# Layer boundaries of a four-layer kernel: group 7 centred late, input on two queues, folding inside the norm, shorter norms

### Which function is being tuned?

```python
def _gn(v, G=32, eps=1e-05):                  # per channel, over all positions
    m = jnp.mean(g, axis=(1, 2, 4), keepdims=True)
    s = jnp.var(g, axis=(1, 2, 4), keepdims=True)
    return ((g - m) / jnp.sqrt(s + eps)).reshape(v.shape)

def _L1_conv_ref(z, mask, norm_in_w, norm_in_b, wp, wg, norm_out_w, norm_out_b, w_out, w_gate):
    h = _layernorm(z, norm_in_w, norm_in_b)   # per position, over 32 channels
    p = jnp.einsum('bijd,ed->bije', h, wp)
    g = jax.nn.sigmoid(jnp.einsum('bijd,ed->bije', h, wg))
    ab = p * g * mask[..., None]
    a, b = jnp.split(ab, 2, axis=-1)
    x = jnp.einsum('bikd,bjkd->bijd', a, b)
    x = _layernorm(x, norm_out_w, norm_out_b)
    out = jnp.einsum('bijd,ed->bije', x, w_out)
    return out * jax.nn.sigmoid(jnp.einsum('bijd,ed->bije', h, w_gate))

x = x + _L0_conv_ref(_gn(x), ...)   # triangle, with biases (n = 0)
x = x + _L1_conv_ref(_gn(x), ...)   # triangle, with a mask (n = 1)
x = x + _L2_conv_ref(_gn(x), ...)   # convolution (CONV = 2)
x = x + _L3_conv_ref(_gn(x), ...)   # triangle (n = 3)
```

### Which lines change?

- Group 7 is centred after set 2 has been projected, into bank 0 (`centre_bank`), and ScalarE copies and squares it after the gate of set 2.
- The input groups are loaded on two queues (SyncE even, ScalarE odd), and the larger parts of the parameters behind them; seven matmuls on `ones` run before the first turn.
- For n = 0 the folding of the weights is done inside the channel norm (into bank 7), and ScalarE keeps its result after the first two squares.
- The channel norm's VectorE chain reads the mean straight from PSUM, its last instruction is not waited for, and VectorE applies the norm as (x - mean) * scale.
- The convolution's groups 6 and 7 are turned back before the norm; `keep_busy` counts change in several places.
- The mask is applied by GpSimd to sets 0 to 25 where it was 0 to 23; VectorE applies it to the rest.

```diff
-MASKED_POOL = 6
+MASKED_SETS = 26
...
+        def centre_bank(g):
+            return g % LAST
...
-        fold_bank = {0: 1, 1: 1, 3: 4}
+        fold_bank = {0: 7, 1: 1, 3: 4}
...
-            for g in range(GROUPS):
+            for g in range(0, GROUPS, 2):
                 sp.dma_start(group(x, g), group(x_in, g)).then_inc(x_loaded[g], 16)
-            at = slice(*PARAM_PARTS[2:4])
-            sp.dma_start(params[:, at], params_in[:, at]).then_inc(params_loaded[2], 16)
+            at = slice(*PARAM_PARTS[1:3])
+            sp.dma_start(params[:, at], params_in[:, at]).then_inc(params_loaded[1], 16)
...
-                    for g in range(MASKED_POOL):
-                        pool.wait_ge(s["operands"], SPS * (g + 1))
-                        mask_operands(pool, g).then_inc(masked, 1)
+                    for first in range(0, MASKED_SETS, SPS):
+                        end = min(first + SPS, MASKED_SETS)
+                        pool.wait_ge(s["operands"], end)
+                        mask_operands(pool, first, end).then_inc(masked, 1)
...
-            for i in range(2):
-                at = slice(*PARAM_PARTS[i:i + 2])
-                act.dma_start(params[:, at], params_in[:, at]).then_inc(params_loaded[i], 16)
+            at = slice(*PARAM_PARTS[0:2])
+            act.dma_start(params[:, at], params_in[:, at]).then_inc(params_loaded[0], 16)
+            for g in range(1, GROUPS, 2):
+                act.dma_start(group(x, g), group(x_in, g)).then_inc(x_loaded[g], 16)
+            at = slice(*PARAM_PARTS[2:4])
+            act.dma_start(params[:, at], params_in[:, at]).then_inc(params_loaded[2], 16)
...
-                if n == 0:
-                    keep_weights(0)
...
-                centre_and_square(DIRECT, GROUPS - 1)
+                if n == 0:
+                    keep_weights(0)
+                centre_and_square(DIRECT, LAST)
                 gate(0)
-                centre_and_square(GROUPS - 1, GROUPS)
                 if n == 0:
                     act.wait_ge(params_loaded[2], 16)
                     unfold(1)
                 gate(1)
                 keep_z(1)
                 gate(2)
+                act.wait_ge(s["centred"], GROUPS)
+                act.activation(group(centred, LAST), bank(centre_bank(LAST)), ACT.Copy)
+                act.activation(group(square, LAST), bank(centre_bank(LAST)), ACT.Square).then_inc(s["squared"], 1)
                 gate(3)
...
-                link(dve.tensor_copy(small[:, 2:3], ps[:, 0, 0:1]))
-                link(dve.tensor_tensor(small[:, 3:4], mean, small[:, 2:3], ALU.subtract))
+                dve.tensor_copy(small[:, 2:3], ps[:, 0, 0:1]).then_inc(dve_step, 1)
+                done[0] += 1
+                link(dve.tensor_tensor(small[:, 3:4], mean, ps[:, 0, 0:1], ALU.subtract))
...
-                link(dve.scalar_tensor_tensor(small[:, 6:7], small[:, 2:3], -1.0, small[:, 5:6], ALU.mult, ALU.mult))
-                dve.sem_inc(scale_ready, 1)
+                dve.scalar_tensor_tensor(small[:, 6:7], small[:, 2:3], -1.0, small[:, 5:6], ALU.mult, ALU.mult)\
+                   .then_inc(scale_ready, 1)
...
-                        dve.tensor_scalar(group(strip_raw, g), group(strip_raw, g), small[:, 5:6], small[:, 6:7],
-                                          ALU.mult, ALU.add).then_inc(s["normed"], 1)
+                        dve.tensor_scalar(group(strip_raw, g), group(strip_raw, g), small[:, 2:3], small[:, 5:6],
+                                          ALU.subtract, ALU.mult).then_inc(s["normed"], 1)
...
-                if n == 0:
-                    pe.wait_ge(S[n]["raw"], 2)
+            def fold_first(i):
+                if i == 0:
+                    keep_busy(1, 2)
                     pe.wait_ge(quarter_set, 3)
-                    pe.wait_ge(params_loaded[1], 16)
-                    pe.matmul(ps[:, fold_bank[n], W1_AT:W1_AT + TAPS], quarter[:, :], par("w1"), start=True, stop=True)
+                else:
+                    pe.wait_ge(S[0]["raw"], GROUPS)
+                    pe.matmul(ps[:, fold_bank[0], W1_AT:W1_AT + TAPS], quarter[:, :], par("w1"), start=True, stop=True)
                     fold(0)
...
-                    keep_busy(4, 2)
-                channel_norm(n, turn_last_back if n == 3 else lambda i: keep_busy(1 + 2 * i, 2))
-                for g in range(GROUPS):
+                    keep_busy(2, 2)
+                if n == 0:
+                    pe.wait_ge(params_loaded[1], 16)
+                    pe.wait_ge(s["raw"], 3)
+                    keep_busy(3, 2)
+                channel_norm(n, fold_first if n == 0 else lambda i: keep_busy(1 + 2 * i, 7 if n == 3 else 2))
+                def centre_group(g):
...
+                    if n == 0 and g == fold_bank[0]:
+                        pe.wait_ge(weights_kept, 1)
...
-                        last = pe.matmul(ps[:, g, u * 128:(u + 1) * 128], strip(strip_raw, SPG * g + u), centre,
+                        last = pe.matmul(ps[:, centre_bank(g), u * 128:(u + 1) * 128], strip(strip_raw, SPG * g + u), centre,
                                          start=True, stop=True)
                     last.then_inc(s["centred"], 1)
+                for g in range(LAST):
+                    centre_group(g)
...
                         wait_z(pe, n, g - 2)
+                        pe.wait_ge(s["squared"], GROUPS)
...
                     if t < 3:
-                        pe.wait_ge(s["squared"], set_bank(t) + 2)
+                        pe.wait_ge(s["squared"], min(set_bank(t) + 2, LAST))
                     else:
                         pe.wait_ge(s["operands"], t - 2)
                     project(t)
+                    if t == 2:
+                        centre_group(LAST)
                     if t % SPS == 1 and t // SPS + 1 < GROUPS:
                         turn_z(t // SPS + 1)
...
-                keep_busy(4 if n == 1 else 1, 0)
+                keep_busy(2 if n == 1 else 1, 0)
...
+            pe.wait_ge(quarter_set, 2)
+            for _ in range(7):
+                pe.matmul(bank(GROUPS - 1, 128), ones[:, :], ones[:, :], start=True, stop=True)
...
-            keep_busy(4, 2)
+            keep_busy(2, 2)
...
-            turn_back(0, 6)
+            turn_back(0, GROUPS)
             triangle(3)
```

More of the change, by code:

```diff
@@ L194, in z_bank, with mask_operands @@
             return bank(g % 2)
+        def centre_bank(g):
+            return g % LAST
         def set_bank(t):
             return 2 + 2 * (t % 3)
-        def mask_operands(engine, g):
-            rows = ab[:, :].rearrange("p (c r) -> p c r", r=SIDE)[:, :, g * RPG:(g + 1) * RPG]
-            m = par("mask")[:, g * RPG:(g + 1) * RPG].unsqueeze(1).to_broadcast([128, 2 * CH, RPG])
+        def mask_operands(engine, first, end):
+            at = slice(first * SET_ROWS, end * SET_ROWS)
+            rows = ab[:, :].rearrange("p (c r) -> p c r", r=SIDE)[:, :, at]
+            m = par("mask")[:, at].unsqueeze(1).to_broadcast([128, 2 * CH, (end - first) * SET_ROWS])
             return engine.tensor_tensor(rows, rows, m, ALU.mult)
@@ L730, in operands @@
                     dst = dst.rearrange("p c (b r) -> p c b r", b=2)
-                    if n == 1 and t >= MASKED_POOL * SPS:
+                    if n == 1 and t >= MASKED_SETS:
                         for i in range(SET_ROWS):
@@ L861, in _ @@
             link(dve.tensor_scalar(w1_scaled[:, :], par("w1_blocks"), small[:, 5:6], None, ALU.mult))
+            dve.wait_ge(scale_ready, CONV + 1)
             link(dve.tensor_scalar(tap_const[:, 0:TAPS], par("w1"), small[:, 6:7], None, ALU.mult))
@@ L1015, in triangle @@
                     fold(1)
-                keep_busy(4 if n == 1 else 1, 0)
+                keep_busy(2 if n == 1 else 1, 0)
                 pe.wait_ge(s["operands"], SETS)
                 if n == 1:
-                    pe.wait_ge(masked, MASKED_POOL)
+                    pe.wait_ge(masked, (MASKED_SETS + SPS - 1) // SPS)
                 if n == 0:
@@ L1096, in after @@
                 return ready
[L1098 to L1102, removed]
             triangle(0)
```

### Where does the old version spend its time?

One profiled execution on the slowest core, in us unless ns is written; L12 is line 12 of the kernel. 1 busy time (PEld: TensorE's weight loads), 2 busy tenths in 40 slices (PEclk: granted clock), 3 DMA queues, 4 the chain that ended last, 5 costly groups with the idle time before them and its releaser, 6 DMA issues.

```text
span 300.3 us, 5313 instructions
## 1 busy us (share of the span) xinstructions
PE 252.1 (84%) x1737; PEld 190.1 (63%) x1737; DVE 218.9 (73%) x564; ACT 168.7 (56%) x323; POOL 141.9 (47%) x167
## 2 busy tenths in 40 slices
PE   2888799999889887999989779988869779999850
PEld 1776355698768762555977769734459535588730
DVE  0787865469998879567799964359978795559992
ACT  2667577686333674883932451454548748776310
POOL 1300068425497000894739930499910028035495
PEclk9999799999999999999999999999979999999995
DMA  7600000000000000000000000000000000000015
GB/s 230 238 2 2 0 0 2 0 2 0 3 1 0 2 0 0 2 1 2 1 0 2 0 2 0 0 3 0 0 0 2 0 1 2 0 3 0 3 70 210
DMA packets 2760, 5.92 MB, mean 20 GB/s; under 512 B 304, under 2 KB 432, under 8 KB 2736
## 3 DMA queue, kind: packets, MB, share of 16 engines
q1 hardware_dynamic: 2448, 4.93, 4.5%
q10 hardware_dynamic: 288, 0.68, 0.7%
HBM read 3.51 MB, written 2.10 MB: 19 GB/s over the span
## 4 chain that ended last, share of the span: by engine, by line
PE 39%; DVE 23%; POOL 17%; issue 10%; ACT 5%; DMA 2%; POOLq 2%; ACTq 1%; SPq 0%; DVEq 0%
PE ps L997 15%; PE ps L978 7%; POOL ab L417 6%; POOL x L422 4%; PE ps L990 3%; DVE part_sums L783 3%; PE ps L1140 3%; POOL strip_raw L457 2%; DMA x<-x_grid 2%; DVE ab L739 2%; DVE ab L735 2%; DVE sums L698 2%; PE ps L950 2%; PE ps L935 2%; PE ps L1034 2%
## 5 line engine op out<-in xcount | busy, mean ns | idle before, releaser
L997 PE MATMUL ps<-w_folded,square 64*128 64x320 f32 x384 | 66.6, 463 | 9.7 <-DVE ab L739 3.9
L510 ACT ACTIVATE gates<-ps 128x384 f32<-128x384 f32 x96 | 47.0, 491 | 23.7 <-PE ps L997 21.5
L997 PEld LDWEIGHTS ps<-w_folded,square 64*128 64x128 f32 x384 | 33.1, 188 | 35.7 <-DVE ab L739 14.0
L739 DVE TENSOR_TENSOR ab<-ps,gates 128x256 f32<-128x256 f32 x88 | 37.0, 423 | 25.5 <-ACT gates L510 21.7
L417 POOL TENSOR_TENSOR ab<-gates,rstd x18 | 29.5, 1672 | 19.2 <-DVEq L812 19.2
L365 POOL TENSOR_TENSOR newton<-var,rstd 128x48 f32<-128x48 f32 x3 | 0.9, 285 | 79.3 <-DVE rstd L613 79.3
L1058 PE MATMUL ps<-w_out_folded,strip_raw 128*128 128x128 f32 x192 | 25.7, 278 | 1.1 <-ACT strip_raw L564 1.1
L492 ACT ACTIVATE strip_raw<-ps x24 | 13.8, 596 | 22.0 <-PE ps L935 14.5
L564 ACT ACTIVATE strip_raw<-ps x24 | 14.0, 597 | 20.0 <-PE ps L1052 20.0
L935 PE MATMUL ps<-params,x 128*128 128x128 f32 x96 | 17.5, 307 | 8.7 <-DMA params<-params_dram 4.8
L1058 PEld LDWEIGHTS ps<-w_out_folded,strip_raw 128*128 128x128 f32 x192 | 23.3, 192 | 2.0 <-ACT strip_raw L564 1.8
(11 more groups left out here) (167 smaller groups left out, 551.7 us busy)
## 6 DMA issues: line engine op xcount, KB each, us to landing
x<-x_grid SPq DMA_DIRECT2D x8, 256.0 KB, 6.2
x_new_grid<-x SPq DMA_DIRECT2D x8, 256.0 KB, 2.0
params<-params_dram SPq DMA_DIRECT2D x1, 713.0 KB, 7.4
params<-params_dram ACTq DMA_DIRECT2D x1, 598.5 KB, 5.8
params<-params_dram ACTq DMA_DIRECT2D x1, 64.0 KB, 4.0
```

Of the source, the lines that this page charges most:

```text
L510: act.activation(dst, src[:, 0:GATES, :, :], ACT.Sigmoid).then_inc(s["gated"], 1)
L739: dve.tensor_tensor(dst, lin[:, GATES:PROJ, :, :], gate, ALU.mult).then_inc(s["operands"], 1)
L997: last = pe.matmul(ps[:, set_bank(t) + b, 0:FOLDED], strip(z_strips, t)[rows, :], w_folded[rows, :], start=True, stop=True)
```

### How long did it take before?

| what | before |
|---|---|
| time, median of 3 runs | 302.09 us (301.72 to 302.57) |
| the profiled execution's own time | 302.1 us |
| its span in the profile | 300.3 us |
| mean granted TensorE clock | 0.977 of full speed |
| TensorE matmul busy | 252.1 us (84%) |
| VectorE busy | 218.9 us (73%) |
| ScalarE busy | 168.7 us (56%) |
| GpSimd busy | 141.9 us (47%) |
| chain that ended last | PE 39%, DVE 23%, POOL 17%, issue 10%, ACT 5% |

### What was predicted before the run?

Short dependent steps at the layer boundaries, not an engine's total, were taken to bind the kernel. Loading 1.5, norms 0.9, late centring 4.0 and convolution's end 1.5 sum to 7.9 us, so 294.2 us, range 291.5 to 297.5.

### What happened to the run time?

Change in run time: -2.3%.

| kernel | median, us | lowest to highest | span of the profiled execution | mean granted clock |
|---|---|---|---|---|
| before | 302.33 (4 runs) | 301.72 to 302.70 | 300.3 us | 0.977 |
| changed | 295.44 (4 runs) | 295.34 to 296.07 | 294.2 us | 0.982 |

The change made the kernel faster by 6.9 us: the ratio of the times is 0.9774, with a 95% interval of 0.9756 to 0.9791. The profiled execution of the changed kernel was the slowest of its four (296.07 us), so the two traces differ by only 6.1 us.

The account below looks back on a forecast made before the run.

Parts of the forecast that it names:

- The boundaries bind, and what they gain reaches the end: Layer boundaries: short dependent steps bind there; the 32 sets behind run at TensorE's pace, so gains should reach the end.
- Late centring: Three triangles: 0.93 us leaves TensorE's path, about 0.5 usable; VectorE's 0.88 us gate wait goes; about 1.3 each, 4.0 together.
- Loading: Start of the kernel: earlier input and a TensorE already at work should give about 1.5 us.
- TensorE already at work: Loading: the first four turns take 1.11 us against 0.46 at the centring's pace; part of the 1.5 us.
- Folding as a risk: Layer n = 0: folding waits for parameters that land later and may hold back the centring; no size given.
- Shorter norms: Norms: one step fewer before the second tiny matmul and the first normed group; 0.35 us for n = 0 and 1, convolution 0.2.
- The convolution's end: Norm behind the convolution: 1.78 us of turning back moves into TensorE's wait for the moments; centring about 1.5 us earlier.
- The mask: Mask shared between GpSimd and VectorE: counted as nothing.
- The strongest way to a slower kernel: Three centrings: less TensorE load lowers its clock to half, 7.4 us apiece, 316.4 us; held improbable, slower by over 0.3% 0.03.

### Why was the prediction right, and which sizes were off?

The forecast was 294.2 us, 7.9 less than before, between 291.5 and 297.5. Measured were 295.44 us, 6.9 less. The main cause of the outcome is the late centring of group 7 in the three triangles. Two thirds of its gain in the triangle n = 1 (0.72 of 1.08 us) come from ScalarE, whose copy and square of group 7 no longer stand between the gates of sets 0 and 1. Late centring undone alone in the changed kernel cost 4.9 us (300.33 us; 3.9 in its run with the highest clock); put alone into the kernel before it gave 3.3 us (298.96 us; 4.1 by the ratio, interval 2.9 to 5.2). A triangle's stage, from VectorE's first norm instruction to the turn of group 3, with which TensorE's even pace begins, is 1.36, 1.08 and 1.08 us shorter in the two traces, 3.5 us together.

- **The boundaries bind, and what they gain reaches the end.** Right. A gap between the traces of 2.27 us behind n = 0 was still 2.27 when VectorE aggregated the moments of n = 1, and 3.72 us behind n = 1 was 3.73 at the convolution. The 32 sets ran at the same 3.19 us for four in both.
- **Late centring, forecast 4.0 us, 1.3 for each triangle.** The mechanism was right in both its parts. The traces have 3.5 us for the three stages, the runs 3.3 to 4.9, so the kernel's time alone doesn't refute the 4.0; the single parts were too large. TensorE loses 0.93 us of centring ahead of the first turn, and VectorE was to use about 0.5 of it: it used about 0.37, in all three layers. VectorE was to win the 0.88 us that it waited for the second gate: with only TensorE's share of the change in place that wait was back at 0.88 us and the stage 0.72 us longer, so 0.72 of it counted. Only for n = 0, where VectorE had waited 2.25 us, was it more, about 1.0.
- **Loading, forecast 1.5 us.** The two traces show only 0.62 us. With the old loading put back in the changed kernel it took 296.72 us, 1.0 to 1.3 more, and the end of the loading (VectorE's aggregation of the first moments) came 1.2 us earlier in the mean of four traces with the new loading than in that of three with the old. As far as the runs tell, the term was somewhat too large, and the changed kernel's trace was a late one. Of its two reasons, "TensorE already at work" failed for the first turn, which took 1.25 us up to ScalarE's copy before and after, and fits the later ones: 28 turns took 6.05 us with the old loading put back, 0.86 for four, against 0.52 for four in the changed kernel. Whether the seven early matmuls or the two queues did this wasn't taken apart. The new order's limit is visible: a wait of 0.96 us for group 5. What delays it isn't settled: with the large parameters held back that wait was gone but the time was the same, 295.38 us.
- **Two queues.** The eight issues of the input took SyncE 4.47 us before, and 1.81 us on SyncE with 2.38 us on ScalarE after, while the stretch up to the first aggregation moved 256 GB/s before and 268 after, and both moved 399 to 425 GB/s in each microsecond from 8 to 11 us. This agrees with the Trainium skill, page "DMA: Bandwidth & Descriptors", section "Issuing engines are not separate DMA queues", by which DMAs started by several engines run on the same 16 DMA engines and only the time to initiate them is saved.
- **Folding as a risk.** It did not come true: the folding ended at 16.78 us and the centring, whose first group was normed at 17.2, started at 17.25. It is close, though: with the large parameters held back the folding waited 0.58 us for GpSimd.
- **Shorter norms, forecast 0.9 us.** Right: 0.29, 0.37 and 0.24 us for n = 0, n = 1 and the convolution. One step less lies ahead of the second tiny matmul, worth 0.13 us for n = 1, and one less ahead of the first normed group, worth 0.24. The sum left out the norm of n = 3, whose chain became shorter too; it lies in the next term.
- **The convolution's end, forecast 1.5 us.** The norm of n = 3 behind it became 1.09 us shorter, of which the shorter chain gives about 0.37, as for n = 1. With the turning back put inside the norm again, and ten idle matmuls behind it where the changed kernel has six, it took 296.64 us, 1.0 to 1.2 more. The forecast did not reckon with the clock of this stretch: in the changed kernel six idle matmuls took 2.83 us there, against 1.54 in the norm of n = 1, and the centring began 0.84 us behind the first norm instruction instead of 0.59. In two other kernels with the same code and the full clock there, the stage that follows took 19.34 and 19.32 us instead of 19.71.
- **The mask, forecast nothing.** Right: from the even pace's start to the product of n = 1 it is 20.46 us before and 20.42 after, though VectorE's masked part fell from 32 to 24 instructions.
- **The strongest way to a slower kernel, a lower clock in all three centrings (316.4 us).** It came only for a moment: the granted clock in them was 1.00 in the first two, and 0.70 in the window from 221 to 223 us, where the third begins, and the mean of the execution was 0.982 against 0.977.

With 1.0 to 1.3 us for the loading in place of the trace's 0.62 the stages sum to 6.5 to 6.8 us, and 6.9 were measured.

### What carries over to other kernels?

Where several engines pass short steps to each other, look at what a busy but uncritical engine does between two steps that another one waits for: here a copy and a square of 1.1 us on ScalarE, needed only later, stood between two gates in each triangle. Moving TensorE's matching work alone gave only a third of the gain of one triangle, so move both, to the latest place that their reader allows. Before a term of a microsecond or less is judged by one trace, look at the same mark in the traces of other kernels that share the stage: the end of the loading varied by 0.8 us between four traces with the same loading.

### What did the runs show of the hardware?

TensorE's clock fell in different places in different executions of nearly the same program, and this was worth as much as a whole term of the change. With the late centring undone it was 0.60 from 16.67 to 20 us, where the changed kernel had 1.00; before the change it was 0.50 from 35 to 36 us, without effect, as VectorE set the pace there: from the turn of group 2 to that of group 3 it took 4.83 us, and 4.83 in n = 1 at the full clock. In the norm behind the convolution TensorE had waited 2.58 us for the moments before the change, and again with the turning back put inside the norm, where the clock was 0.56 from 217.5 to 219 us, just behind the first tiny matmul at 216.88. In the changed kernel the wait is 1.00 us, and the clock was 0.95 from 217 to 219 us and 0.50 from 219 to 221; with the old loading put back the same six idle matmuls took 1.54 us, at a granted clock of 1.00. Over all eight traces: where TensorE had waited 2.57 or 2.58 us the clock fell behind the wait in three of three, and where it had waited 1.00 us in two of five. A shorter wait there went with fewer falls, but no run shows that it is the cause.

The granted clock does not show everything about TensorE's pace. With the old loading put back it reads 1.00 from 7 to 13 us, and four turns took 0.86 us there; in the changed kernel it reads 1.00 too, and four turns took 0.52 us at 9.73.

Each window at one level shows 0.50 or 1.00, which are 1.2 and 2.4 GHz. This agrees with the two states that the Trainium skill names on the page "TensorE: Matmul & The Clock Gate", in Part 1 on the clock gate, and with its remark there that the moment of the transition behind a kernel's start varies from run to run. Here whole falls came and went between executions, in the middle of the kernel too.
